# Delta stage of a fused kernel: inverse and key products as tiles of 32 columns, half of the heads with reversed blocks

### What is the reference?

```python
q = l2norm(jax.nn.silu(h @ Wq).reshape(b, s, H, DK))
k = l2norm(jax.nn.silu(h @ Wk).reshape(b, s, H, DK))
v = jax.nn.silu(h @ Wv).reshape(b, s, H, DV)
...
def step(Sst, inp):
    q_t, k_t, v_t, a_t, b_t = inp
    Sst = Sst * a_t[..., None, None]
    kv = jnp.einsum('bhd,bhde->bhe', k_t, Sst)
    delta = (v_t - kv) * b_t[..., None]
    Sst = Sst + jnp.einsum('bhd,bhe->bhde', k_t, delta)
    o_t = jnp.einsum('bhd,bhde->bhe', q_t, Sst) * scale
    return (Sst, o_t)
...
gate = (h @ Wg).reshape(b, s, H, DV)
o = rms_norm(o) * o_norm_w * jax.nn.silu(gate)
return o.reshape(b, s, H * DV) @ Wo
```

### What does the change do?

The inverse products, one matmul of 128x128 by 256 columns for each head, become four with a stationary of 32x32, each over 32 partitions and over the columns behind its block (224, 192, 160 and 128 of 256). The key products become four with a stationary of 128x32, over 256, 192, 128 and 64 columns. Heads 2, 3, 6 and 7 have their blocks in reversed order on the partitions, so that two heads of different kind use different tiles of the array at the same time; their results lie in different banks of PSUM. To serve this, the beta values, the norm columns, the decays' start, the stored blocks and the picked columns are laid out anew: the lanes go out in 8 DMAs a row instead of 4, `norm_columns` has four more small matmuls and `keep_columns` one more VectorE instruction. `project_v` comes ahead of `norm_columns` on TensorE, `decays` ahead of `keep_columns` on VectorE, and the waits for the inverses come at the end of the row before. GpSimd's clearing of `di` goes.

```diff
+    def kind(h):
+        return h // 2 % 2
+    def at(h):
+        return 4 * kind(h) + h // 4 * 2 + h % 2
+    def row_group(h, g):
+        return g ^ CROSS * kind(h)
+    def turned(ap):
+        return bass.AP(ap.tensor, ap.offset + (NB - 1) * BL, [list(ap.ap[0]), [-BL, NB], [1, BL]])
+    def by_kind_of_head(ap):
+        return ap.rearrange("p (a c b) -> p c a b", a=2, c=2)
+    PRODUCTS = [(j, g) for j in (0, 2, 1, 3) for g in range(NB)]
+    def lanes_of(part):
+        return slice(part * BL, (part + 1) * BL)
...
-        di = m.sb("di", [128, 2, GB * H, T])
+        di = m.sb("di", [128, 2, GB * H, BL])
...
-                    for g in range(NB):
-                        sp.dma_start(dram["lanes"][p.pair, g, p.b * H:(p.b + 1) * H, :, :].rearrange("h j i -> j h i"),
-                                     la[g * BL:(g + 1) * BL, p.slot, :, g * BL:(g + 1) * BL]).then_inc(lanes_out[p.half], 16)
+                    for part in range(NB):
+                        for c in range(2):
+                            four = slice(c * HH, (c + 1) * HH)
+                            sp.dma_start(dram["lanes"][p.pair, part, p.b * H + c * HH:p.b * H + (c + 1) * HH, :, :].rearrange("h j i -> j h i"),
+                                         la[lanes_of(part), p.slot, four, lanes_of(part ^ CROSS * c)]).then_inc(lanes_out[p.half], 16)
...
-                        sp.dma_start(di[g * BL:(g + 1) * BL, pair, two, g * BL:(g + 1) * BL],
+                        sp.dma_start(di[lanes_of(g), pair, two, :],
...
-                    nc.tensor.matmul(q_cols, nrow[:, T:], w["headpick"][:], start=True, stop=True).then_inc(s["ncol_made"], 1)
-
-                def key_products(p, i):
-                    for j, h in enumerate(range(i * HH, (i + 1) * HH)):
-                        last = nc.tensor.matmul(x_ps[i][:, j, :], kq[:, p.half, h, 0:T], kq[:, p.half, h, :], start=True, stop=True)
+                    for g in range(NB):
+                        nc.tensor.matmul(k_at[lanes_of(g), HH:], nrow[:, lanes_of(row_group(2, g))], w["headpick"][:, HH:], start=True, stop=True)
+                    nc.tensor.matmul(q_cols, nrow[:, T:2 * T], w["headpick"][:], start=True, stop=True).then_inc(s["ncol_made"], 1)
+                def key_products(p, i, whole=False):
+                    by_kind = lambda ap: ap.rearrange("p (a t) -> p a t", t=T)
+                    for j, g in PRODUCTS:
+                        h, first = i * HH + j, 0 if whole else g * BL
+                        last = nc.tensor.matmul(by_kind(x_ps[i][lanes_of(row_group(h, g)), j, :])[:, :, first:], kq[:, p.half, h, lanes_of(g)],
+                                                by_kind(kq[:, p.half, h, :])[:, :, first:], start=True, stop=True)
                     last.then_inc(s["kkq_made"], 1)
                 def invert(r, i):
-                    for j, h in enumerate(range(i * HH, (i + 1) * HH)):
-                        last = nc.tensor.matmul(x_ps[i][:, j, :], di[:, r.pair, r.b * H + h, :], la[:, r.slot, h, :], start=True, stop=True)
+                    for j in (0, 2, 1, 3):
+                        h = i * HH + j
+                        for g in range(NB):
+                            rows, first = lanes_of(row_group(h, g)), (g + 1) * BL
+                            last = nc.tensor.matmul(x_ps[i][lanes_of(g), j, first:], di[rows, r.pair, r.b * H + at(h), :], la[rows, r.slot, at(h), first:],
+                                                    start=True, stop=True)
                     last.then_inc(s["ca_made"], 1)
...
-                    if r.b % 2 == 0:
-                        pe.wait_ge(inv_in[r.b // 2][r.pair], (t + 1) * 16 * NB)
+                    if not looped(t) and k and r.b % 2 == 0:
+                        inverses_placed(r, t)
                     for i in range(2):
-                        if looped(t) or k == 0:
-
-                            pe.wait_ge(s["sq_kept"], r.n + AHEAD + 1)
-                        else:
+                        if not looped(t) and k:
                             pe.wait_ge(s["ad_kept"], (r.n - 1) * 2 + i + 1)
                             if g is not None and g > 0:
                                 pe.wait_ge(s["y_kept" if i else "rl_kept"], g if i else g * HT)
                         invert(r, i)
+                    for i in range(2):
+                        project_v(r, i)
                     if looped(t):
...
+                        if k % 2:
+                            inverses_placed(Row(t, k + 1), t + (k + 1) // RING)
                         norms(p)
...
-                            key_products(p, i)
+                            key_products(p, i, k == 0)
...
-                nc.gpsimd.memset(di[:], 0.0)
...
-                    ch.link(nc.vector.tensor_scalar(squares, k_cols, EPS, None, ALU.add))
-                    nc.vector.tensor_scalar(eps_q, q_cols, EPS, EPS * T, ALU.add, ALU.mult)
-                    ch.link(nc.vector.reciprocal(ck[:], squares))
+                    ch.link(nc.vector.tensor_scalar(ck[:], k_at, EPS, None, ALU.add))
+                    nc.vector.tensor_scalar(by_kind_of_head(squares), k_cols.rearrange("p c (a b) -> p c a b", a=2), EPS, None, ALU.add)
+                    nc.vector.tensor_scalar(by_kind_of_head(eps_q), q_cols.rearrange("p (c a b) -> p c a b", c=2, a=2), EPS, EPS * T, ALU.add, ALU.mult)
+                    ch.link(nc.vector.reciprocal(ck[:], ck[:]))
                     nc.vector.tensor_tensor(ck[:], ck[:], bt[:], ALU.mult).then_inc(s["ck_made"], 1)
...
-                        last = nc.vector.scalar_tensor_tensor(by_kind(la[:, p.slot, h, :]), by_kind(x_ps[i][:, j, :]), ck[:, h:h + 1],
+                        last = nc.vector.scalar_tensor_tensor(by_kind(la[:, p.slot, at(h), :]), by_kind(x_ps[i][:, j, :]), ck[:, at(h):at(h) + 1],
...
+                        decays(q)
                         keep_columns(q, arg[:, 0:H], qn[:])
-                        decays(q)
```

More of the change, by code:

```diff
@@ L2000, in delta_rule @@
     SOLVED = [sum(len(pieces(v)) for v in range(wave)) for wave in range(WAVES + 1)]
+    CROSS, STORED = NB - 1, 16 * NB * 2
+    def kind(h):
[11 more added lines that the diff above has]
+        return slice(part * BL, (part + 1) * BL)
     with ExitStack() as ctx:
@@ L2008, in delta_rule @@
         ball = m.sb("ball", [128, GROUPS + 1, GB * H])
+        ball_at = m.sb("ball_at", [128, GROUPS + 1, GB * H])
         bt = m.sb("bt", [128, H])
@@ L2044, in delta_rule @@
         w_ps = m.ps("wp", [128, HH, T])
-        k_rows, k_cols, q_cols = n_ps[:, 0:2 * T], n_ps[:, 256:256 + H], n_ps[:, 256 + H:256 + 2 * H]
+        k_rows, k_at, q_cols = n_ps[:, 0:2 * T], n_ps[:, 256:256 + H], n_ps[:, 256 + 12:256 + 20]
+        k_cols = n_ps[:, 256:256 + 2 * H].rearrange("p (c s) -> p c s", c=2)[:, :, 0:HH]
         ring2 = lambda name: [m.sem(f"{name}{i}") for i in range(2)]
@@ L2105, in store_lanes @@
                     sp.wait_ge(s["la_kept"], p.n * 2 + 2)
-                    for g in range(NB):
-                        sp.dma_start(dram["lanes"][p.pair, g, p.b * H:(p.b + 1) * H, :, :].rearrange("h j i -> j h i"),
-                                     la[g * BL:(g + 1) * BL, p.slot, :, g * BL:(g + 1) * BL]).then_inc(lanes_out[p.half], 16)
+                    for part in range(NB):
[3 more added lines that the diff above has]
+                                         la[lanes_of(part), p.slot, four, lanes_of(part ^ CROSS * c)]).then_inc(lanes_out[p.half], 16)
                 def load_lanes(p):
                     for half in range(2):
-                        sp.wait_ge(lanes_out[half], p.four * 128 + 128)
+                        sp.wait_ge(lanes_out[half], (p.four + 1) * 2 * STORED)
                     sp.wait_ge(s["dd_made"], p.four + 1)
@@ L2135, in load_first @@
                     for half in range(2):
-                        sp.wait_ge(lanes_out[half], 64 * (late + 1))
+                        sp.wait_ge(lanes_out[half], STORED * (late + 1))
                     for g in range(NB):
@@ L2385, in turn_weights, with inverses_placed @@
                     last.then_inc(s["win_turned"], 1)
+                def inverses_placed(r, t):
+                    pe.wait_ge(inv_in[r.b // 2][r.pair], (t + 1) * 16 * NB)
                 def step(t, k):
                     r, q, p, before, g = Row(t, k), Row(t, k + AHEAD), Row(t, k + AHEAD + 1), Row(t, k - 1), group_of(t, k)
-                    if r.b % 2 == 0:
-                        pe.wait_ge(inv_in[r.b // 2][r.pair], (t + 1) * 16 * NB)
+                    if not looped(t) and k and r.b % 2 == 0:
+                        inverses_placed(r, t)
                     for i in range(2):
-                        if looped(t) or k == 0:
-                            pe.wait_ge(s["sq_kept"], r.n + AHEAD + 1)
-                        else:
+                        if not looped(t) and k:
                             pe.wait_ge(s["ad_kept"], (r.n - 1) * 2 + i + 1)
@@ L2400, in step @@
                         invert(r, i)
```

(24 more changed lines are left out.)

### What did one profiled run look like?

How to read it: one execution, slowest core, us unless ns; L and a number is a source line. 1 busy time by engine, 2 the same in 40 slices (tenths; PEclk the granted TensorE clock), 3 DMA queues, 4 the chain that set the end, 5 groups by cost and what they waited for, 6 DMA issues and landing times. The chain is left out here.

```text
span 2091.6 us, 37282 instructions
## 1 busy us (share of the span) xinstructions
PE 1739.6 (83%) x12051; PEld 1241.6 (59%) x12051; DVE 1257.5 (60%) x3243; ACT 1067.9 (51%) x3158; POOL 879.3 (42%) x1095
## 2 busy tenths in 40 slices
PE   0898729973299849999869899999999999899887
PEld 0354419963189826565557677767777777555433
DVE  7577634534345377777657566655665666456556
ACT  0433204431144328888545466656665666655643
POOL 0236646646546513343318766070607060622233
PEclk9988659985599959999979999999999999999988
DMA  2920013322122250000023221212121212210001
GB/s 63 414 66 24 29 61 115 107 89 71 41 72 72 59 194 22 25 25 25 25 68 86 62 57 47 56 47 57 46 57 47 56 46 60 59 46 25 25 11 41
DMA packets 155838, 135.89 MB, mean 65 GB/s; under 512 B 87957, under 2 KB 128214, under 8 KB 153494
## 3 DMA queue, kind: packets, MB, share of 16 engines
q1 hardware_dynamic: 146582, 115.08, 18.3%
q0 software_dynamic: 9088, 18.70, 2.8%
HBM read 77.17 MB, written 56.54 MB: 64 GB/s over the span
## 5 line engine op out<-in xcount | busy, mean ns | idle before, releaser
L2683 DVE TENSOR_TENSOR delta_sv<-delta_sv,delta_zp 32x256 f32<-32x256 f32 x384 | 161.3, 420 | 167.0 <-PE delta_zp L2324 160.8
L825 POOL DMA_INDIRECT y<-moe_y,moe_aim x156 | 177.1, 1135 | 149.6 <-DVE moe_y L1318 62.5
L2596 POOL TENSOR_TENSOR delta_dd<-delta_ll,delta_minus 128x1024 f32<-128x1024 f32 (+1 forms) x9 | 25.9, 2875 | 381.1 <-DMA delta_ll<-lanes 381.0
L1778 ACT ACTIVATE field_p<-field_sp,field_nm 128x128 f32<-128x128 f32 x512 | 179.9, 408 | 1.7 <-DVE field_nm L1862 1.6
L2603 POOL TENSOR_TENSOR delta_dd<-delta_dd,delta_prod 128x30 f32<-128x30 f32 (+11 forms) x270 | 153.5, 568 | 21.2
L2601 POOL TENSOR_TENSOR delta_prod<-delta_ll,delta_dd 128x30 f32<-128x30 f32 (+11 forms) x270 | 142.1, 526 | 21.1
L2324 PE MATMUL delta_zp<-delta_sv,delta_ct 128*32 128x128 f32 x1536 | 121.0, 279 | 21.1 <-DVE delta_sv L2683 13.3
L2292 PE MATMUL delta_xp<-delta_la,delta_di 128*128 128x256 f32 x512 | 123.1, 395 | 13.3 <-DMA delta_di<-inverses 6.8
L1778 ACT ACTIVATION_READ_ACCUMULATOR field_p<-field_sp,field_nm 128x1 f32 x512 | 127.7, 249 | 0.0
L2292 PEld LDWEIGHTS delta_xp<-delta_la,delta_di 128*128 128x128 f32 x512 | 98.3, 196 | 38.7 <-issue 25.7
L2324 PEld LDWEIGHTS delta_zp<-delta_sv,delta_ct 128*32 128x32 f32 x1536 | 69.7, 109 | 85.5 <-DVE delta_sv L2683 51.5
(11 more groups left out here) (564 smaller groups left out, 4530.8 us busy)
## 6 DMA issues: line engine op xcount, KB each, us to landing
delta_al<-alpha SPq DMA_DIRECT2D x33, 512.0 KB
pairs<-c_none SPq DMA_DIRECT2D x16, 1032.0 KB, 16.3
moe_xg<-pairs SPq DMA_DIRECT2D x78, 129.0 KB
moe_yt<-y SPq DMA_DIRECT2D x16, 512.0 KB, 4.4
w_E<-in_E_dram SPq DMA_DIRECT2D x1, 4624.0 KB, 36.7
w_E<-in_E_dram SPq DMA_DIRECT2D x8, 578.0 KB
lanes<-delta_la SPq DMA_DIRECT2D x128, 32.0 KB, 1.7
delta_di<-inverses SPq DMA_DIRECT2D x64, 64.0 KB, 2.3
```

The source lines that it names most:

```text
L825: nc.gpsimd.indirect_dma_start(results, bass.IndirectOffsetOnAxis(ap=aim[:, t % AR, j:j + 1], axis=0), y[:, t % YS, j, :], None).then_inc( ...
L1778: last = nc.scalar.activation(p[:, slot, h, :], s_ps[i][:, k, :], ACT.Exp, bias=nm[:, slot, h:h + 1], accum_out=zs[:, slot, h:h + 1])
L2683: nc.vector.tensor_tensor(sv[rows, two, :], sv[rows, two, :], z_ps[2 * pair // HH][rows, at, :], ALU.subtract).then_inc(s["z_kept"], 1)
```

### What were the times without the change?

| | before |
|---|---|
| measured, median of 3 (lowest to highest) | 2082.1 us (2080.24 to 2090.83) |
| the profiled execution: time, span | 2093.72 us, 2091.6 us |
| TensorE (PE) busy | 1739.6 us, 83% of the span |
| VectorE (DVE) busy | 1257.5 us, 60% |
| ScalarE (ACT) busy | 1067.9 us, 51% |
| GpSimd (POOL) busy | 879.3 us, 42% |
| mean granted TensorE clock | 0.905 |
| inverse products, matmul busy | 123.1 us, from 1155.6 to 1959.9 us of the span |
| key products, matmul busy | 116.4 us |

### Did it help?

New time over old: 0.9754, so faster.

| | before | after |
|---|---|---|
| measured, median (lowest to highest) | 2086.5 us (2080.2 to 2092.7), 4 runs | 2035.1 us (2031.8 to 2041.2), 4 runs |
| ratio, 95% interval | | 0.9754 (0.9726 to 0.9781) |
| span of the profiled execution | 2091.6 us | 2031.1 us |
| TensorE (PE) busy | 1739.6 us | 1657.8 us |
| DVE, ACT, POOL busy | 1257.5, 1067.9, 879.3 us | 1254.3, 1067.6, 864.9 us |

The kernel became 51 us faster. TensorE's busy time fell by 82 us, more than that of any other engine, at the same granted clock. A row's begin is the start of its inverse products.

The account below looks back on a forecast made before the run. TensorE was taken to bound the delta loop. Gains of 2.8 us less costs of 1.2 gave 1.6 a row, 1.2 kept: 29 us over 24 rows, with the last 8 rows 33 in all, so 2049 us, range 2018 to 2076.

Parts of the forecast that it names:

- Inverse products: Inverse products of a looped delta row: 3.72 us would become 2.2, between 3.3 and 1.6, a gain of 1.5 us.
- Key products: Key products of a looped delta row: 1280 instead of 2048 columns, 3.62 us to about 2.3, a gain of 1.3.
- Changes between full width and tiles: TensorE in a looped row: about four more such changes at 0.20 us idle time each, a cost of 0.8 us.
- Norm columns: Norm columns of a looped row: four more small products would cost about 0.4 us.
- Loss to ScalarE: ScalarE's copy, only 1.6 us ahead of the key products, would cut a looped row's gain from 1.6 to 1.2 us.
- Last rows: Last 8 rows of the delta stage: some 0.5 us gain each, from the inverse products alone.
- The preamble: Preamble of the delta stage: no gain, since its end waits for GpSimd's inverses.
- The way to a slower kernel: Delta rows: tiles take turns, record issue dominates, both groups stay some 3.7 us, 1.2 us extra; about 2111 us; chance 0.08.

### Why was the prediction right on the gain, and which terms of it were mis-sized?

The forecast was 2049 us, in 2018 to 2076; measured were 2035.1. It had the direction and the mechanism, but gave a looped row 1.2 us where it gained 1.83: 0.8 us was charged for changes between full width and tiles, which cost about half of that by the rows below, and the gain of the inverse products was put 0.4 us too low.

- **Main cause.** TensorE sets the pace of the delta stage (97.67 of 100 us busy before), and the change makes its inverse and key products shorter by letting tiles in different places of the array work at the same time: from 3.72 to 1.72 us and from 3.62 to 2.38 us in each row. With the inverse products alone back at full width the kernel took 2077.2 us, 42 more, with the key products over all their columns 2062.2 us, 27 more, and with both undone 2102.4 us, above the kernel before. With the same number and size of tiles but no reversed heads it took 2091.8 us: the reversed order, which spreads the columns over the tiles, carries the gain.
- **Inverse products, mis-sized.** The forecast took 2.2 us, between 3.3 (tiles of one column group take turns) and 1.6 (they run side by side). They took 1.72: side by side, nearly in full. That the issue of 64 records would hold them up did not come about. The gain in the row was 1.91 us and not 1.5.
- **Key products, right in duration, with less gain.** By the columns of the busiest group 2.3 us was forecast and 2.38 measured. From start to start the group's gain is 1.07 us, where 1.3 was forecast.
- **Changes between full width and tiles, the step that failed.** The forecast charged 0.2 us for each of four added changes, 0.8 us a row, from a 0.20 us idle time of the weight loads. That gap is on the side of the weight loads, while the matmuls of the group before still run. On the matmul side there is no idle time: in the trace after, the 32x32 tiles start at 1438.46 and last 1.72 us, and the full-width value product starts at 1440.11. But a full-width group behind tiles is longer by 0.10 us. The value product takes 1.98 us behind the 32x32 tiles, and 1.88 with the inverse products back at full width; the gate product takes 1.98 behind the key products in tiles, and took 1.88 before. Before the change the inverse products paid this, behind the norms' tiles: 3.72 us, where the key products with the same 16 records of 256 columns took 3.62. A change into tiles cost 0.09: with the value product put back directly ahead of the key products it took 1.89 us from its start to theirs, and 1.80 before, when they were of full width. By these rows an estimate for four changes is 0.4 us and not 0.8, and part of it is already in the norm columns' 0.42, where two of the four changes lie. The Trainium skill says in "TensorEngine Tiling (Array Packing)", section "Key Properties", that a change of tiling mode drains the engine. The 0.10 us agree with a cost of that kind, though no row shows the drain itself.
- **Norm columns, right.** Forecast at 0.4 us more, measured at 0.42. The forecast gave no row for its figure, so that it came so close is partly luck.
- **Loss to ScalarE, right.** The forecast took off 0.4 us a row because ScalarE's copy of the inverse products came only 1.6 us ahead of the key products; they now wait 0.48 us for it. With the inverse products back at full width that wait was gone, and 1.91 us more of them lengthened the row by 1.05 us only; the 0.48 us are the largest part of the difference.
- **Sum.** The inverse products gave 1.91 us and the key products 1.07; the norm columns cost 0.42, the wait for ScalarE 0.48, and the value product, the gate product and the waves 0.25. That leaves 1.83 us a row, 43.8 us over 24. The 0.13 us of it that the waves lost, to a wait for VectorE, were not in the forecast.
- **Last rows, mis-sized.** They were forecast at 0.5 us each, 4 in all, and gave 7.2 us over the seven periods from row 24 to row 31, and 2.6 us more from there to the end. The later of these periods went from 26.3 to 24.6 us, a gain of 1.7, near the 1.91 of the inverse products, while the first grew from 21.2 to 23.5. The preamble gave nothing, as forecast: 92.0 us before and after. Its end waits for the load of GpSimd's inverses in both, by the profile 6.8 us before and 5.5 after. In all the traces show 43.8 + 7.2 + 2.6 = 53.6 us, where the medians differ by 51.4.
- **The way to a slower kernel,** that tiles of one column group take turns and records cost more to issue than their columns, did not come about: the inverse products took 1.72 us, near the 1.63 that side by side gives by the columns (an estimate: 4 x 224 columns on a tile, two records each, 0.91 ns a column).

### What carries over to other kernels?

Where matmuls are tiled, add up the columns for each tile of the array and, where all rows are used, for each column group: in these float32 products the busiest one set the time, while the number of instructions did not show. Tiles that all lie on the diagonal gain little over the block-diagonal full-width product (3.21 against 3.72 us); turning half of the heads around so that it uses the other diagonal is what brings the factor (1.72). Read the price of a change between full width and tiles from the length of the matmul groups, 0.10 us here, and not from the idle time of the weight loads. And look at what the next engine in the chain does: of the 1.91 us, 0.48 were lost at once to a wait for ScalarE's copy.

### What did the runs show of the hardware that was not expected?

- Tiles of 32x32 in the same column group but on different rows ran at the same time almost perfectly, in float32: 1.72 us against 1.63 worked out from columns, and 3.21 where they shared one tile.
- A tile costs little to issue: 64 matmul records, each with its own weight load, fit in 1.72 us, 27 ns for each pair.
- Going from tiles to full width showed no idle time between matmuls, but the full-width group behind tiles took 0.10 us more: 1.98 us for the value product behind 32x32 tiles, and 1.88 behind a full-width group.
